# The first attention front of a two-layer decoder: root mean squares by selector products of 256 columns

## What was changed

Sums: the squares become the moving operand, with 256 columns, and a selector of 32 or 48 columns the weights, so that the sums of one part lie on 32 or 48 partitions (8 heads by the part's halves of units) by 256 columns, accumulated in bank 3 or 7. The parts are now units 0 and 1, then 2 to 4. Roots: ScalarE's Sqrt, VectorE's reciprocal and one Newton step, with the gain multiplied in by GpSimd. The scales are spread by a selector product of 256 columns for each half of a unit, without GpSimd's widening. The orders of the four engines change with it. The value projection moves from behind query batch 1 to behind the last sums (half of it) and behind the last spreading (the other half), with its bias as one product; ScalarE copies the values out last. The weights' loads are divided over two queues, the biases go to 3 partitions and the gain to 48 instead of 128, and GpSimd adds the residual's bias behind the front instead of ahead of it.

```diff
@@ gpsimd
+            alone(pool.tensor_copy(spread_of[0:48, :, :].rearrange("p j (d h) -> p j d h", h=8),
+                                   ident[0:48, 0:48].rearrange("p (j h) -> p j h", h=8).unsqueeze(2)
+                                   .to_broadcast([48, 6, HD, 8])), ones_set)
-            residual_bias(0, bo)
-            def widen_scales(u):
...
+            def gained_roots(part):
+                n = 8 * SLOTS[part]
+                pool.wait_ge(A[0]["scales"], 2 * part + 1)
+                pool.tensor_scalar(root_gained[0:n, :], roots[0:n, part, :], gain_cols[0:n, part:part + 1], None, ALU.mult)\
+                    .then_inc(A[0]["gained"], 1)
...
-            for u in range(3):
-                widen_scales(u)
+            gained_roots(0)
             low(0)
             low(KEYS)
-            widen_scales(3)
-            widen_scales(4)
+            gained_roots(1)
             for u in range(2, UNITS):
                 low(u)
+            residual_bias(0, bo)
@@ scalar
+                def root(part):
+                    n = 8 * SLOTS[part]
+                    act.wait_ge(a["summed"], part + 1)
+                    nc.scalar.activation(roots[0:n, part, :], bank((3, 7)[part], S, 0, n), ACT.Sqrt, scale=1.0 / HD,
+                                         bias=root_bias[0:n, :]).then_inc(a["rooted"], 1)
...
                 if L == 0:
+                    act.wait_ge(bias_split, 2)
+                    nc.scalar.activation(table_probe[:, :], root_bias[:, :], ACT.Sqrt)
                     squares_and_swap(0)
                     squares_and_swap(KEYS)
+                    root(0)
                     squares_and_swap(2)
-                    act.wait_ge(ones_set, 4)
-                    values_out()
+                    high(0)
                     squares_and_swap(3)
-                    high(0)
                     high(KEYS)
                     middle(0)
+                    squares_and_swap(4)
+                    middle(KEYS)
+                    root(1)
                     high(2)
-                    middle(KEYS)
-                    squares_and_swap(4)
+                    high(3)
                     middle(2)
-                    high(3)
                     high(4)
                     middle(3)
                     middle(4)
+                    act.wait_ge(ones_set, 6)
+                    values_out()
@@ vector
-            def root_mean_squares(part):
...
+            def inverse_roots(part):
+                a = A[0]
+                n = 8 * SLOTS[part]
+                y, t_, sums = roots[0:n, part, :], root_part[0:n, :], bank((3, 7)[part], S, 0, n)
+                dve.wait_ge(a["rooted"], part + 1)
+                v.reciprocal(y, y).then_inc(a["scales"], 1)
+                dve.wait_ge(a["scales"], 2 * part + 1)
+                link(v.scalar_tensor_tensor(t_, y, -0.5 / HD, y, ALU.mult, ALU.mult))
+                link(v.scalar_tensor_tensor(t_, sums, HD * RMS_EPS, t_, ALU.add, ALU.mult))
+                dve.wait_ge(a["gained"], part + 1)
+                v.scalar_tensor_tensor(y, t_, 1.5, root_gained[0:n, :], ALU.add, ALU.mult).then_inc(a["scales"], 1)
...
-                    rotate(0)
-                    rotate(KEYS)
-                    rotate(2)
-                    root_mean_squares(0)
-                    rotate(3)
+                    turned_part(0)
+                    add_swapped(0)
+                    turned_part(KEYS)
+                    inverse_roots(0)
+                    add_swapped(KEYS)
+                    turned_part(2)
                     scaled(0)
+                    add_swapped(2)
+                    remainder(0)
                     scaled(KEYS)
-                    remainder(0)
+                    turned_part(3)
+                    remainder(KEYS)
+                    add_swapped(3)
+                    turned_part(4)
+                    inverse_roots(1)
+                    add_swapped(4)
                     scaled(2)
-                    remainder(KEYS)
-                    rotate(4)
+                    scaled(3)
                     remainder(2)
-                    root_mean_squares(1)
-                    scaled(3)
                     scaled(4)
                     remainder(3)
                     remainder(4)
@@ tensor
-                    for m in range(2):
-                        for k in range(2):
-                            last = mm(bank(7, 8, scale_columns(u) + 16 * m + 8 * k), squares[u][:, m, k * P:(k + 1) * P],
-                                      by_head[:, :], start=True, stop=True)
+                    for m in range(2):
+                        part, slot = scale_slot(u, m)
+                        n = 8 * SLOTS[part]
+                        last = mm(bank((3, 7)[part], S, 0, n), by_head[:, 40 - 8 * slot:40 - 8 * slot + n], squares[u][:, m, :],
+                                  start=(slot == 0), stop=(slot == SLOTS[part] - 1))
...
-                            last = nc.tensor.transpose(unit0(u, m)[:, k * P:(k + 1) * P], scales_wide[u][:, m, k, :],
-                                                       ident[:, :])
+                        last = mm(unit0(u, m), spread_of[0:n, slot, :], roots[0:n, part, :], start=True, stop=True)
...
                     project_queries(0)
                     project_keys()
-                    project_queries(1)
-                    project_values()
                     sum_squares(0)
                     sum_squares(KEYS)
-                    sum_squares(2, True)
+                    project_queries(1)
+                    spread_scales(0)
+                    spread_scales(KEYS)
                     project_queries(2)
-                    for u in range(3):
-                        spread_scales(u)
+                    sum_squares(2)
                     project_queries(3)
                     sum_squares(3)
-                    sum_squares(4, True)
-                    for u in range(3, UNITS):
+                    sum_squares(4)
+                    project_values(0, 4)
+                    for u in range(2, UNITS):
                         spread_scales(u)
+                    project_values(4, TT)
```

More of the change, by code:

```diff
@@ L104, in post_ln_decoder_two_layers @@
         UNITS = B + 1
[L105 to L108, removed]
+        SLOTS = (4, 6)
+        root_part = sb("root_part", [P, S])
+        root_gained = sb("root_gained", [P, S])
         mx = sb("mx", [P, 2, 2, H])
@@ L195, in post_ln_decoder_two_layers @@
         ones16 = carve(25088 + NB // 2, [3, S], BF16)
-        gain8 = carve(25440, [P, UH])
-        by_head = carve(25440 + UH, [P, 8])
+        by_head = carve(25440, [P, 88])
+        root_bias = carve(25528, [P, 1])
+        gain_cols = carve(25529, [P, 2])
+        gain_rows = carve(25532, [P, 48])
+        spread_of = carve(15360, [P, 6, P])
+        roots = PT_words[:, 2560:3072].rearrange("p (k s) -> p k s", k=2)
         bias_turned = PT[0:3, 0, 0:NB]
@@ L210, in post_ln_decoder_two_layers @@
         rope_wide = carve(22528 + 1536, [P, 2, 2, HD * 8])
-        scales_wide = [PT_words[:, 512 * u:512 * u + 512].rearrange("p (m k n) -> p m k n", m=2, k=2) for u in range(UNITS)]
         pieces0 = [carve(16384 + 768 * u, [P, 3, 2 * S], BF16) for u in range(UNITS)]
@@ L279, in post_ln_decoder_two_layers @@
         w_loaded = {k: sem(f"{k}_loaded") for k in
-                    ("ident", "const", "tables", "l0", "wo0", "f", "c", "w1", "w2", "l1", "xw", "m1_0", "m1_1", "m2")}
+                    ("ident", "const", "tables", "l0", "fc", "w1", "w2", "l1", "xw", "m1_0", "m1_1", "m2")}
         bias_loaded = sem("bias_loaded")
@@ L312, in post_ln_decoder_two_layers @@
         A = [{k: sem(f"l{L}_{k}") for k in
-              (("proj_read", "squared", "swapped", "swap_read", "summed", "scales", "widened", "spread", "scaled", "v_proj"),
+              (("proj_read", "squared", "swapped", "swap_read", "summed", "rooted", "scales", "gained", "swept", "spread", "scaled", "v_proj"),
                ("lat", "lat_ready", "sinks"))[L] +
@@ L340, in post_ln_decoder_two_layers @@
         group([wo0n[:, r, dc * P:(dc + 1) * P] for dc in range(DC) for r in range(2)],
-              woT[0][:, :, :].rearrange("p a b -> p (a b)"), P, 512, False, "wo0")
+              woT[0][:, :, :].rearrange("p a b -> p (a b)"), P, 512, False, "tables")
         NG0 = len(G)
@@ L344, in post_ln_decoder_two_layers @@
             group([c_nat[:, b + k, r, :] for k in range(2) for r in range(2)],
-                  ctxT[:, b:b + 2, :].rearrange("p a b -> p (a b)"), P, 512, False, "c")
+                  ctxT[:, b:b + 2, :].rearrange("p a b -> p (a b)"), P, 512, False, "fc")
         group([xwn[:, k, :] for k in range(2)], xwT[:, :, :].rearrange("p a b -> p (a b)"), P, 256, False, "xw")
@@ L365, in post_ln_decoder_two_layers @@
             group([f_nat[:, b, r, dc * P:(dc + 1) * P] for dc in range(DC) for r in range(2)],
-                  fT[:, b, :, :].rearrange("p a b -> p (a b)"), P, 512, False, "f")
```

(114 more changed lines are left out.)

## What the kernel has to compute

```python
q = (jnp.einsum('bsd,ed->bse', x, Wq) + bq).reshape(b, s, H, HD).transpose(0, 2, 1, 3)    # H = 16, HD = 16
k = (jnp.einsum('bsd,ed->bse', x, Wk) + bk).reshape(b, s, KVH, HD).transpose(0, 2, 1, 3)  # KVH = 4
v = (jnp.einsum('bsd,ed->bse', x, Wv) + bv).reshape(b, s, KVH, HD).transpose(0, 2, 1, 3)
q = q * rsqrt(mean(q * q, axis=-1, keepdims=True) + EPS)
k = k * rsqrt(mean(k * k, axis=-1, keepdims=True) + EPS)
q, k = rope(q), rope(k)      # [t1*cos + t2*sin, -t1*sin + t2*cos]
q = q * q_gain[None, :, None, None]
attn = softmax(causal(q * HD ** -0.5 @ k^T)); out = (attn @ v) @ Wo^T + bo
x = layernorm(x + out)
```

## Baseline

| | |
|---|---|
| median of 3 runs | 451.5 us (446.19, 451.62, 451.5) |
| the profiled execution | 446.49 us, span 444.8 us |
| TensorE busy | 380.2 us (85%) |
| VectorE busy | 312.5 us (70%) |
| ScalarE busy | 212.6 us (48%) |
| GpSimd busy | 117.1 us (26%) |
| mean granted clock of TensorE | 0.941 |

### One profiled run, no edit

The page is one execution under the profiler, slowest core; times in us unless marked ns, Lnnn a source line. Parts: engine busy times, 40 slices in busy tenths (PEclk is TensorE's granted clock), DMA queues, the critical chain, the costliest instruction groups (busy, mean ns, idle before and its releaser), DMA issues.

```text
span 444.8 us, 7559 instructions
## 1 busy us (share of the span) xinstructions
PE 380.2 (85%) x2780; PEld 297.2 (67%) x2780; DVE 312.5 (70%) x810; ACT 212.6 (48%) x406; POOL 117.1 (26%) x149
## 2 busy tenths in 40 slices
PE   1999366899878856579999989999988999999993
PEld 1787344577666544458976656677767888888883
DVE  0534779787787989867645898789478855857545
ACT  1531451465563696776646345565544244422320
POOL 6411240743961236306246600001011000001001
PEclk9976679899999988779999999999999999999997
DMA  5920552200000000000006995551000000000101
GB/s 173 313 89 0 142 160 57 73 12 1 2 4 0 2 0 0 2 0 1 0 2 153 212 197 118 109 146 47 1 1 1 1 0 1 0 2 1 49 0 47
DMA packets 22873, 23.61 MB, mean 53 GB/s; under 512 B 3181, under 2 KB 21685, under 8 KB 22581
## 3 DMA queue, kind: packets, MB, share of 16 engines
q1 hardware_dynamic: 21972, 22.86, 20.4%
q10 hardware_dynamic: 864, 0.27, 0.3%
HBM read 11.56 MB, written 1.05 MB: 28 GB/s over the span
## 4 chain that ended last, share of the span: by engine, by line
PE 62%; DVE 25%; ACT 5%; issue 3%; DMA 2%; POOL 1%; SPq 0%; DVEq 0%; POOLq 0%; ACTq 0%
PE PS L2608 12%; PE PS L2624 7%; DVE mx L1480 4%; PE PS L2260 4%; PE PS L2548 3%; PE PS L2532 3%; PE PS L2301 2%; PE PS L2225 2%; PE PS L421 2%; PE PS L2158 2%; DVE mx L1475 2%; PE PS L2270 2%; PE PS L1996 2%; PE PS L2040 2%; PE PS L2100 2%
## 5 line engine op out<-in xcount | busy, mean ns | idle before, releaser
L1050 ACT ACTIVATE PT<-PS 128x512 f32<-128x512 f32 x96 | 53.5, 595 | 33.0 <-PE PS L2225 32.9
L2608 PE MATMUL PS<-arena_r 128*128 128x512 f32 x264 | 64.4, 393 | 0.0
L2608 PEld LDWEIGHTS PS<-arena_r 128*128 128x128 f32 x264 | 48.3, 188 | 9.2
L808 POOL TENSOR_SCALAR va<-mv 128x4 f32<-128x4 f32 x11 | 5.5, 500 | 176.3 <-DVE mv L1322 176.3
L2624 PEld LDWEIGHTS PS<-arena_r 128*128 128x128 f32 x264 | 34.4, 191 | 1.6
L2624 PE MATMUL PS<-arena_r 128*128 128x256 f32 x264 | 34.9, 283 | 0.0
L1871 DVE TENSOR_TENSOR V<-PS,xb 128x512 f32<-128x512 f32 x21 | 14.5, 692 | 27.5 <-PE PS L2608 27.4
L2158 PE MATMUL PS<-masks,ident 128*128 128x512 bf16 x72 | 28.0, 389 | 4.7 <-DVE mx L1480 4.2
L1256 ACT ACTIVATE V<-PS 128x512 f32<-128x512 f32 x22 | 13.2, 598 | 39.3 <-PE PS L2608 39.3
L421 PE MATMUL PS<-ident,arena 128*128 128x128 f32 (+4 forms) x154 | 20.8, 278 | 9.8 <-POOL arena L773 8.3
L1480 DVE TENSOR_REDUCE mx<-PS 128x4 f32<-128x1024 f32 (+1 forms) x24 | 27.2, 1133 | 0.3 <-PE PS L2208 0.3
(11 more groups left out here) (271 smaller groups left out, 921.6 us busy)
## 6 DMA issues: line engine op xcount, KB each, us to landing
arena<-arena SPq DMA_DIRECT2D x24, 260.0 KB, 5.6
arena<-arena SPq DMA_DIRECT2D x30, 128.0 KB, 2.5
arena<-in_L_ffn_w SPq DMA_DIRECT2D x2, 1408.0 KB
arena<-in_L_ffn_w SPq DMA_DIRECT2D x2, 1024.0 KB, 10.3
arena<-in_L_ffn_w SPq DMA_DIRECT2D x2, 704.0 KB, 5.6
arena<-in_fside_BxS2xS SPq DMA_DIRECT2D x1, 1024.0 KB, 12.8
out<-x SPq DMA_DIRECT2D x4, 256.0 KB, 2.2
x<-in_x SPq DMA_DIRECT2D x1, 768.0 KB, 9.1
```

The source lines that it names most:

```text
L1050: nc.scalar.activation(PT[:, n % 2, 512 * j:512 * (j + 1)], bank(3 + j), ACT.Exp, scale=NEG_SCALE)\
L2608: last = mm(bank(2 * (n % 2) + gu), wp[c][:, gu, c_ * P:(c_ + 1) * P], xp[5][:, c, blk * 512:(blk + 1) * 512], start=(step == 0 and c == 0 ...
```

## Timing with the edit

Run time went down by 0.56%.

| | before | changed |
|---|---|---|
| median of 20 runs | 450.17 us (446.19 to 451.62) | 447.5 us (444.12 to 452.23) |
| ratio | 1 | 0.9944, 95% interval 0.9919 to 0.9969 |
| profiled execution, span | 446.49, 444.8 us | 446.51, 444.8 us |
| first row maximum | 62.84 us | 57.47 us |

The account below looks back on a forecast made before the run. VectorE's way to the first row maximum, with its waits for handovers, was taken to bound the front; that maximum comes at about 47 us, 16 us earlier, so 451.5 - 16 = 435.5 us, range 428 to 444.

Parts of the forecast that it names:

- The first step: Front: the first sums are sent right behind the keys, so the first scales come some 12 us earlier.
- with 6 to 7 us of waits left: Front: VectorE's own work about 21 us from a first turn at about 19 us, plus these waits; first maximum about 47 us.
- the roots: Front: a root costs a ScalarE step, three VectorE steps and one of GpSimd beside them, instead of twelve dependent ones.
- The strongest way to no gain: Behind the front: clock near half doubles TensorE's 11.27 us at 62 to 81 us; about 453 us; within 2%: chance 0.11.
- The values at the end: End of the front: half of the values beside the second roots and half at the end, with no separate time given.
- the later stages follow microsecond for microsecond: Behind the first maximum: later stages keep their work and no later load is due, so the 16 us reach the end.

## Review

### Why the prediction was wrong

**Main cause.** The new order of the front makes TensorE wait at three places (for 3.3, 1.8 and 2.5 us), and behind each wait its granted clock falls to half (0.54, 0.50 and 0.50 to 0.59). The first row maximum comes at 57.47 us instead of the forecast 47, and the changed kernel gains 2.5 us (ratio 0.9944) instead of 16. When these waits were filled with 13 products whose results nobody reads, and nothing else was changed, the clock stayed full from 15 to 50 us, the first row maximum came at 51.88 us, and the kernel ran in 0.9737 of the time before (0.9663 to 0.9811): 9.3 us more gain (0.9944 - 0.9737 of 450.17 us). So the half clock accounts for 5.6 of the 10.5 us that are missing at the first maximum (6.6 us counted from where VectorE's work begins, 38.1 against 31.5 us); the rest is in the terms below. That the 436.23 us of this kernel lie near the forecast 435.5 is in part luck: the kernel before took 447.08 us beside it, and 0.9737 of 450.17 us is 438.3.

**The first step held.** The first scales were forecast some 12 us earlier: their spreading moved from 41.66 to 29.45 us.

**The step that failed: "with 6 to 7 us of waits left".** From a first turn (VectorE's first multiplication by the cosines) at about 19 us, VectorE was to have about 21 us of work and 6 to 7 us of waits, so that the first maximum came at about 47. The turn came at 19.34. From there to the first maximum VectorE worked 23.97 us and waited 14.2 (38.13 less 23.97). With the 13 idle products it worked 24.68 and waited 6.8 of 31.5 us. So the wait was in effect priced for TensorE at full clock; at half clock it is twice that. Most of the difference is VectorE's wait for ScalarE's swapped copies, which wait for the projections: 8.0 us behind the first turn, and 3.4 with the idle products.

**The work was priced 3 us too low: the roots.** VectorE's work from the first turn to the first maximum did not shrink, 23.90 us before and 23.97 now, where 21 were forecast. The prediction counted three VectorE steps for a root in place of twelve; there are four, and one is a reciprocal of 256 columns that takes 1.73 us where the others take 0.41. The two roots take about 6 us of VectorE in either kernel. From the end of the sums to the first spreading the round takes 4.3 us, and 4.6 before: the shorter chain of instructions is hardly a shorter chain of time. With a constant in place of the reciprocals the first maximum came 4.0 us earlier (53.52) and the ratio was 0.9887; 2.2 us of that are their own time. The rest came with a clock that rose from 0.68 to 1.00 between 32 and 41 us, in one trace; that the clock brought it is argued, not shown.

**The clock was seen, in the wrong place.** The strongest way to no gain, a clock near half behind the front with a time of 453 us, was priced for the stretch from 62 to 81 us. There the clock was 0.85 and TensorE's busy time rose from 11.27 to 13.74 us instead of doubling; the half clock acted inside the front. The trace of before had the sign of it: 0.69, 0.52 and 0.54 of full clock from 24 to 32, 32 to 41 and 50 to 62 us. On clock states the Trainium skill, page "TensorE: Matmul & The Clock Gate", section "What's actually happening", says that a gate halves TensorE's clock by how busy the engine has lately been; this trace agrees with the halving, with 0.50 from 32 to 36.4 us behind the wait that ended at 29.45.

**The values at the end were not free.** They were counted in without a price. The scores wait for their copy, which ends at 56.15 us, and VectorE stands idle 2.7 us ahead of the first maximum. With all values ahead of the last spreading the first maximum came at 55.15 us; a quarter of them then stood in TensorE's first wait for the roots, so that a part of these 2.3 us can be the clock's.

**The front's gain was not carried to the end whole.** The prediction had the later stages follow microsecond for microsecond. In the traces the changed kernel leads by 5.4 us at the first maximum and by 3.3 at the second restacking of the maxima (92.81 against 96.15 us), because at half clock the score products, and no longer VectorE, set the first maxima: from 56.4 to 61.7 us the chain of waits runs over them. Behind that the two traces lose another 2.3 us between 143 and 201 us, where the clock is 0.77 and 0.63 in the stretches 160 to 180 and 180 to 200 against 0.83 and 0.74, and the last 1.0 us by 306 us. Whether the change causes that is open: the executions of before differ by as much among themselves.

In four traces whose front ended earlier (all values ahead of the last spreading, a constant for the reciprocals, query batch 2 ahead of the first spreading, 13 idle products) GpSimd's first variance step came at 114 to 115 us and the second one 26.6 us later, instead of 23.6, with the clock at 0.83 to 0.85 between 120 and 140 us where the changed kernel had 1.00; what decides on that was not tried. Nor is it shown where the whole gain of the 13 idle products arises: the trace of an execution of 442.55 us leads the changed kernel's by 5.6 us at the first maximum, 2.9 at the second variance step and 4.0 at the end, and the three executions of 435.39 to 436.30 us left no trace.

### What to carry to other kernels

A stage of handovers in which TensorE waits a few microseconds for roots, then bursts, is to be priced twice: with the burst at full clock and at half. Products that are due anyway can be worth more in such a wait than the wait itself: with query batch 2 put into the wait of 1.8 us the first maximum came 3.3 us earlier, though at the end the ratio of 0.9901 is not clear of 0.9944. Filling has a price as well: with 26 idle products instead of 13 the last ones ran 1.5 us past the end of the wait, and the first maximum came at 55.75 us instead of 51.88. When an earlier stage of a trace already shows a granted clock near 0.5, no sum that takes its products at full clock should carry a narrow range. A shorter list of instructions must be priced per instruction: one reciprocal of 256 columns costs as much as four of the other steps.

### What the runs showed of the hardware

- In the changed kernel the half clock comes behind the wait: it lasts from 17.3 to about 21 us behind the wait that ended at 15.8, and from about 48 to 61 us behind the wait that ended at 47.2, over products that follow one another closely. 12 records of the spreading took 4.65 us there and 2.83 at full clock. With query batch 2 ahead of the first spreading it came within the wait, at 42 us of a wait that ended at 43.12.
- The length of the wait alone does not decide. A wait of 1.76 us was followed by half clock (at 29.45 us), and one of 0.26 us (with the 13 unread products) or 0.30 us (with a constant for the reciprocals) by 1.00 from 32 to 41 us. But 0.50 us (with all values ahead of the last spreading) were followed by 0.61 from 32 to 36.4 us, and 0.69 us (with the 13 unread products, ahead of the second spreading) by 1.00 up to 50 us.
- Half clock also comes without a wait. In the trace of before TensorE worked without a pause from 15 to 41 us, and its clock fell from 1.00 to 0.50 at 27 us, over value products of 64 columns (the four that start at 26.24 us took 0.66 us, those that start at 26.96 took 1.10). Such products alone do not bring it either: with query batch 2 ahead of the first spreading, all values ahead of the last and a constant for the reciprocals, the values ran from 39.6 to 43.4 us, and the clock was 1.00 up to 50 us. What decides is open.

```profile
24.00:32.00 8.00, 8.00 (x42) 6.76 (x42) 3.46 (x6) 1.84 (x4) 0.04 (x1) 0.69 0.16 52
```

```profile
26.24 0.66 PE L2062 MATMUL PS<-wqkvT,xT 128*128 128x64 f32 x4
...
26.96 1.10 PE L2062 MATMUL PS<-wqkvT,xT 128*128 128x64 f32 x4
```

- VectorE's reciprocal took 1.73 us for 256 columns on 32 partitions and 1.75 on 48, against 0.41 and 0.42 for a two-operation step of the same tile: 4.2 times as long, and the same for either number of partitions. The Trainium skill, page "VectorE: DVE Perf Modes", section "First, the fixed hardware budget", says that the reciprocal is an iterative divide with a repeat count of 8; the ratio measured here is 4.2, and the measured duration is what counts.
- GpSimd's multiplication by the gain took 1.07 us for the same 32 by 256 tile, so that VectorE waited 0.46 us for a step meant to run beside it.
